# Reordering VectorE's and ScalarE's passes within a block of the scan stage

## The edit

VectorE's `attn_sec` is split into `attnp` (attn_b and its statistics) and `r2p` (r2b, its statistics and magnitude). In block b, `attnp(b - 1)` now stands between the x statistics and the casts, `r2p(b - 1)` between the casts and the scans, and the scans of b stand last. ScalarE's `ln23` is split the same way: `ln2p(b - 1)` now stands between ln1f and the gu evictions, `ln3p(b - 1)` stays behind them. TensorE's and GpSimd's lists, the buffers and all arithmetic are the same.

```diff
--- before.py
+++ after.py
@@ -475,7 +475,20 @@
                 for k in range(DT):
                     v.tensor_scalar(lbv[:, k, :], ones_ta[:], lamx[:, k:k + 1],
                                     None, op0=ALU.mult)
-                def attn_sec(b):
+                def scans_sec(b):
+                    seg = b % SEGB
+                    for k in range(DT):
+                        gcnt = DT * b + k
+                        v.wait_ge(sem("s_gu"), gcnt + 1)
+                        if b >= 2:
+                            v.wait_ge(sem("s_a2"), TPB * (b - 1))
+                        init = 0.0 if seg == 0 else ybv[(b - 1) % 2][:, k, TA - 1:TA]
+                        isc = v.tensor_tensor_scan(ybv[b % 2][:, k, :], lbv[:, k, :],
+                                                   gu_b[gcnt % 2][:], init,
+                                                   op0=ALU.mult, op1=ALU.add)
+                        inc("s_y", isc)
+
+                def attnp(b):
                     for t in range(TPB):
                         ta = TPB * b + t
                         v.wait_ge(sem("s_a2"), ta + 1)
@@ -489,6 +502,8 @@
                         v.bn_stats(bn6a[:, 6:12], attn_b[ta % 2][:, 512:1024])
                         ia2 = v.bn_aggr(bn2a[ta % 2][:], bn6a[:])
                         inc("s_st2", ia2)
+
+                def r2p(b):
                     for t in range(TPB):
                         ta = TPB * b + t
                         v.wait_ge(sem("s_t2"), ta + 1)
@@ -519,6 +534,8 @@
                         v.bn_stats(bn6[:, 6:12], x_buf[b % 2][:, t * D + 512:t * D + 1024])
                         ia0 = v.bn_aggr(bn2[ta % 2][:], bn6[:])
                         inc("s_st0", ia0)
+                    if b >= 1:
+                        attnp(b - 1)
                     for gi in range(GPB):
                         grp = GPB * b + gi
                         tt = gi // (DT // 4)
@@ -530,24 +547,16 @@
                             lTv[b % 2][:, 4 * q:4 * q + 4, 128 * tt:128 * (tt + 1)],
                             ps_t2[grp % 2][:].rearrange("p (q r) -> p q r", q=4))
                         inc("s_lte", ie)
-                    for k in range(DT):
-                        gcnt = DT * b + k
-                        v.wait_ge(sem("s_gu"), gcnt + 1)
-                        if b >= 2:
-                            v.wait_ge(sem("s_a2"), TPB * (b - 1))
-                        init = 0.0 if seg == 0 else ybv[(b - 1) % 2][:, k, TA - 1:TA]
-                        isc = v.tensor_tensor_scan(ybv[b % 2][:, k, :], lbv[:, k, :],
-                                                   gu_b[gcnt % 2][:], init,
-                                                   op0=ALU.mult, op1=ALU.add)
-                        inc("s_y", isc)
                     if b >= 1:
-                        attn_sec(b - 1)
-                attn_sec(NBLKA - 1)
+                        r2p(b - 1)
+                    scans_sec(b)
+                attnp(NBLKA - 1)
+                r2p(NBLKA - 1)
 
             @blk.scalar
             def _(a):
                 a = _Proxy(chains["a"], a)
-                def ln23(b):
+                def ln2p(b):
                     for t in range(TPB):
                         ta = TPB * b + t
                         a.wait_ge(sem("s_st2"), ta + 1)
@@ -565,6 +574,8 @@
                                            AF.Identity, bias=bias2[:],
                                            scale=rstd2c[b % 2][:, t:t + 1])
                         inc("s_t2", it2)
+
+                def ln3p(b):
                     for t in range(TPB):
                         ta = TPB * b + t
                         a.wait_ge(sem("s_st3"), ta + 1)
@@ -596,6 +607,8 @@
                                           bias=bias0s[b % 2][:, t:t + 1],
                                           scale=rstd0s[b % 2][:, t:t + 1])
                         inc("s_ln1", i1)
+                    if b >= 1:
+                        ln2p(b - 1)
                     for k in range(DT):
                         gcnt = DT * b + k
                         a.wait_ge(sem("s_u"), gcnt + 1)
@@ -606,8 +619,9 @@
                                           scale=vecs3[:, DT + k:DT + k + 1])
                         inc("s_gu", ig)
                     if b >= 1:
-                        ln23(b - 1)
-                ln23(NBLKA - 1)
+                        ln3p(b - 1)
+                ln2p(NBLKA - 1)
+                ln3p(NBLKA - 1)
 
             @blk.tensor
             def _(t):
```

## The computation

```python
def _layernorm(x, axis=-1, eps=1e-5):
    m = jnp.mean(x, axis=axis, keepdims=True)
    v = jnp.var(x, axis=axis, keepdims=True)
    return (x - m) / jnp.sqrt(v + eps)
...
def _L0_attn_ref(x, lambda_log, gamma, W_in, b_in, W_out, b_out):
    B, L, D = (32, 2048, 1024)
    u = jnp.einsum('bld,ed->ble', x, W_in) + b_in
    lam = jnp.exp(lambda_log)
    gu = gamma * u
    def step(h, gu_t):
        h = lam * h + gu_t
        return (h, h)
    _, hs = jax.lax.scan(step, jnp.zeros((x.shape[0], x.shape[2]), x.dtype), jnp.swapaxes(gu, 0, 1))
    y = jnp.swapaxes(hs, 0, 1)
    return jnp.einsum('bld,ed->ble', y, W_out) + b_out + x
...
# _L0_ffn_ref: weights quantized to three values, activations to 8 bits (both products), hidden size 4096
    h = jax.nn.gelu(_bitlinear(x, w1), approximate=False)
    return _bitlinear(h, w2)
...
x = x + _layernorm(_L0_attn_ref(_layernorm(x, axis=-1), ...), axis=-1)
x = x + _layernorm(_L0_ffn_ref(_layernorm(x, axis=-1), ...), axis=-1)
```

## Baseline

| | |
|---|---|
| Time, median of 2 (range) | 4925.04 us (4923.6 to 4926.48) |
| Profiled execution: its own time, its span | 4929.84 us, 4928.3 us |
| Busy over the span: PE, DVE, ACT, POOL | 57%, 60%, 34%, 5% |
| Scan stage (first x statistics to last r2b pass) | 540.5 to about 1964 us |
| One block of it, 1546.79 to 1591.41 us: busy PE, DVE, ACT | 27.23, 27.20, 16.33 us |
| In that block, output product, first to last matmul | 1571.69 to 1584.56 us, 12.9 us |
| In that block, the four casts to lnT, first start to last end | 1553.21 to 1557.72 us, 4.5 us |
| Granted TensorE clock, mean of the core | 0.765 |

### Profiler output for the unedited kernel

The page is one execution under the profiler, slowest core; times in us unless marked ns, Lnnn a source line. Parts: engine busy times, 40 slices in busy tenths (PEclk is TensorE's granted clock), DMA queues, the critical chain, the costliest instruction groups (busy, mean ns, idle before and its releaser), DMA issues. The chain is left out here.

```text
span 4928.3 us, 40272 instructions; the slowest of 8 cores (4861.9 to 4928.3 us)
## 1 busy us (share of the span) xinstructions
PE 2813.6 (57%) x12088; PEld 1529.5 (31%) x12088; DVE 2940.1 (60%) x2626; ACT 1673.8 (34%) x2053; POOL 224.7 (5%) x406
## 2 busy tenths in 40 slices
PE   2000465666565664355555555555555539999998
PEld 2000344444444443122222222222222214444444
DVE  5542466666556666588888888888888832222222
ACT  0000233333333333455555555555555511111111
POOL 1000000000000000000000000000000000000000
PEclk7555677677666766677777777777777769999999
DMA  7889311111111111211111111111111145556664
GB/s 224 235 226 116 120 39 48 52 52 42 44 52 52 52 39 64 98 60 60 60 60 60 60 60 60 60 60 60 60 60 60 56 137 152 152 151 153 153 154 128
DMA packets 467191, 447.31 MB, mean 91 GB/s; under 512 B 405008, under 2 KB 405008, under 8 KB 456224
## 3 DMA queue, kind: packets, MB, share of 16 engines
q0 software_dynamic: 68384, 344.04, 20.6%
q1 hardware_dynamic: 398592, 100.68, 12.2%
HBM read 193.02 MB, written 150.99 MB: 70 GB/s over the span
## 5 line engine op out<-in xcount | busy, mean ns | idle before, releaser
L836 PE MATMUL ps_h<-w1T,qdT 128*128 128x512 bf16 x4096 | 1033.6, 420 | 977.9 <-DMA qdT<-qd 977.9
L948 PE MATMUL ps_f<-w2T,qhT 128*128 128x512 bf16 x4096 | 886.7, 380 | 75.4 <-DMA qhT<-qhscr 75.4
L836 PEld LDWEIGHTS ps_h<-w1T,qdT 128*128 128x128 bf16 x4096 | 429.5, 106 | 1582.0 <-issue 1195.0
L147 ACT ACTIVATE h_b<-ps_h,zerov,g3s 128x512 f32<-128x512 f32 x512 | 398.0, 777 | 569.0 <-PE ps_h L836 569.0
L948 PEld LDWEIGHTS ps_f<-w2T,qhT 128*128 128x128 bf16 x4096 | 401.3, 98 | 560.8 <-issue 79.2
L648 PE MATMUL ps_t<-identt,ln1f 128*128 128x128 f32 x512 | 122.6, 420 | 766.1 <-ACT ln1f L147 736.7
L147 DVE BATCH_NORM_STATS2 bn<-ffn 128x6 f32<-128x512 f32 x128 | 88.8, 694 | 582.3 <-ACT ffn L147 575.4
L147 DVE TENSOR_TENSOR bh<-y0h,r16h 128x4096 bf16<-128x4096 f32 x64 | 283.2, 4426 | 209.3 <-ACT r16h L147 209.3
L147 ACT ACTIVATE y0h<-h_b,halfv,sch_all 128x4096 f32<-128x4096 f32 x64 | 243.2, 3801 | 358.5 <-DVE sch_all L147 358.5
L147 DVE TENSOR_REDUCE amh<-h_b 128x1 f32<-128x4096 f32 x64 | 282.9, 4420 | 123.5 <-ACT h_b L147 123.5
L660 PE MATMUL ps_u<-lnT,winT 128*128 128x256 f32 x2048 | 327.7, 328 | 38.4 <-DVE lnT L147 38.0
(11 more groups left out here) (109 smaller groups left out, 2512.8 us busy)
## 6 DMA issues: line engine op xcount, KB each, us to landing
wstg<-w POOLq DMA_DIRECT2D x32, 2048.0 KB, 10.8
qhscr<-qh_b POOLq DMA_DIRECT2D x64, 1024.0 KB, 5.1
x_buf<-x POOLq DMA_DIRECT2D x32, 1024.0 KB, 6.3
r2scr<-r2b POOLq DMA_DIRECT2D x64, 512.0 KB, 3.0
r2B<-r2scr POOLq DMA_DIRECT2D x64, 512.0 KB, 5.8
r2C<-r2scr POOLq DMA_DIRECT2D x64, 512.0 KB, 4.7
y<-outb POOLq DMA_DIRECT2D x64, 512.0 KB, 3.0
wstg<-w_in POOLq DMA_DIRECT2D x2, 2048.0 KB, 13.7
```

Of the source, the lines that this page charges most:

```text
L147: ins = f(*a, **k)
L836: last = t.matmul(ps_h[q % 6][:], qdTv[ta % 2][:, j, :], w1v[:, j, 512 * hs:512 * (hs + 1)], start=(j == 0), stop=(j == DT - 1))
L948: last = t.matmul(pslice, qhTv[ta % 2][:, j, :], w2v[:, j, 512 * half:512 * (half + 1)], start=(j == 0), stop=(j == HT - 1))
```

## A guess before measuring

No engine fills the scan stage; a serial loop of 44.1 us a block bounds it. New terms 12.9 + 3.4 + 4 + 10.8 + 8.5 = 39.6, taken as 39.3, save about 150 us over 31 blocks: 4775 us, range 4715 to 4840.

## Measured

Run time went down by 3.9%.

| | before | after |
|---|---|---|
| Median of all runs (range) | 4927.28 us of 10 (4902.39 to 5087.04) | 4757.75 us of 11 (4703.85 to 4871.78) |
| Ratio of after to before, 95% interval | | 0.9614 (0.957 to 0.9658) |
| Profiled execution: its own time, its span | 4929.84, 4928.3 us | 4710.99, 4709.4 us |
| One block of the scan stage, mean of 31 | 44.1 us | 37.2 us |
| Granted TensorE clock, mean of the profiled core | 0.765 | 0.786 |

What follows compares the result with a forecast made beforehand.

Steps and rivals of the forecast that it cites:

- The change removes no work; it breaks this loop: Scan stage: VectorE's passes, then the late x request and wait, form a serial 44.1 us block; the change saves 4.8 us.
- The load of x is hidden: Scan stage: the second residual sum, now ahead of eight scans, allows the next load early, hiding VectorE's 3.8 us wait.
- The new loop: Scan stage: the previous block's attention part waits for its own product; product through scans sums to 39.6 us, taken as 39.3.
- The mis-sized term: Output product after the scans, in the new loop: 12.9 us as drawn before, by the clock 9.8 to 12.9.
- A smaller miss the other way: Scans against the projection's other 32 matmuls: 4.2 us at full clock or 6.9 at half, about 3.5 around, 8.5 in all.
- The strongest way to the other side: TensorE's pauses keep half clock, product about 17 us, block some 46 us, kernel about 4985 us; no separate chance given.

## Review

### Why the prediction was right

**The main cause.** Two delays of one loop in the scan stage were taken out, about 3.4 us a block and half of the gain each. The load of x is asked for ahead of the scans and no longer waited for, and VectorE's attention passes fill the time in which it had waited for the layernorm output and its transposes. A block fell from 44.1 to 37.2 us. Moving only the attention passes gave 40.8 us a block, hiding only the load with a third buffer 40.8, the two together 37.3; taking either out of the changed kernel lengthened it to 40.9 (load late again) and 41.1 (attention passes behind the casts).

The gain does not need a faster TensorE. In the kernel with attention passes moved and third buffer, VectorE never waits for the output product, transposes and projection take what they took before, and the block is 37.3 us all the same.

**"The change removes no work; it breaks this loop": right.** VectorE's busy time is 2939.5 us against 2940.1 before. TensorE's instructions and the stages around are the same, and 215 us of the 219 by which the profiled span fell are the 31 blocks of the scan stage (1368.5 us before, 1153.6 after). The Trainium skill (Perfetto Trace Analysis, section Roofline) says that with matmul and HBM use both low a kernel is bound by stalls and dependencies; this trace agrees: over the span before no engine was busy for more than 60%, DMA moved 91 GB/s in the mean, and the change saved time without saving bytes or work.

**The load of x is hidden: right.** It was 3.8 us of VectorE's idle time in each of 31 blocks; after, VectorE waits for it once, 1.8 us. Hidden alone it was worth 3.4 us a block. Standing ahead of the scans, the residual passes also give the projection time to fill its buffers, and VectorE's waits for gu fell from 5.9 to 2.8 us in a block; but VectorE now waits 3.5 us for the output product, which takes that back. That is why the place of the residual passes was worth no more than the load: with the third buffer and the passes behind the scans a block took 37.3 us, with 5.8 us of waits for gu and none for the product; with the passes ahead of them it took 37.2. The Trainium skill (DMA: Bandwidth & Descriptors, section Rules for kernel authors) advises to issue a transfer early and to wait on it late; here the same 1 MB load, issued 12.3 us ahead of its use, no longer showed.

**The new loop runs through the output product, the second attention pass, the casts, the residual passes and the scans: right.** Forecast 12.9 + 3.4 + 4 + 10.8 + 8.5 = 39.6 us, taken as 39.3; measured 10.4 (product 9.9, with seams), 3.2, 3.8, 10.8 and 9.2, before rounding 37.5 us in one block, and 37.2 in the mean.

**The mis-sized term is the product.** It was put at 12.9 us, as drawn before, with 9.8 as its lower end and only 0.3 us of that taken into the sum. It took 9.9 us at a granted clock of 1.00 in all 32 blocks; in the block of before that was drawn, it ran at 0.73. As VectorE now waits for it, its length counts: in the kernel with the attention passes behind the casts, three products of 15.9 us in place of 9.9 lengthened the step to the next product from 40.8 to 47.4 us and more. By that, an estimate, a product of 12.9 us would have cost the changed kernel about 3 us a block, 40.2 us instead of 37.2, and some 90 us in all. So the step was right in its place and wrong in its size, and the trace before does not tell what the clock does in the new order.

What goes with it is the pause ahead of the product. TensorE had paused 3.2 us before, waiting for VectorE to read the product's buffer (ps_a); now it pauses 2.0 us, for the last scan. Behind a pause of 3.2 us no product took less than 11.4 us, in the kernel before, with the third buffer alone, or with added matmuls. Behind one of 2.0 us it took 9.9 us in 32 of 32 blocks of the changed kernel, in 30 of 32 with attention passes moved and third buffer, in 27 of 32 with the attention passes alone, but in only 14 of 32 with the load late again, where the others took 11.4 or more. So the length of the pause does not settle it by itself, and the cause of the clock's fall stays open.

A smaller miss the other way is the scans, 9.2 us for 8.5: the second half of the projection ran at 0.69 and took 5.9 us, where the forecast's two ends were 4.2 and 6.9 (the 6.9 is 32 x 0.215; with the 0.21 printed it would be 6.7). Product and scans together make 1.5 of the 2.1 us by which the block came out shorter than the 39.3 forecast; 0.4 are the attention pass and the casts, the rest lies between one block and the mean. So the time saved was some 190 us (1 - 0.9614 of 4927) where about 150 were forecast. The median of 4757.75 us lies 17 us under the 4775 forecast, and that closeness is partly luck: by the ratio it would be 4737.

**The strongest way to the other side** was that TensorE's new pause in mid projection keeps its clock at half and stretches product and projection to a block of 46 us. Half of it came about: the projection's halves stood at 0.57 and 0.69 after. It cost little, because the first half (6.6 us) runs beside 10.8 us of residual passes. The product stayed at full clock, which the forecast had not counted on.

**Open.** What transposes and projection at full clock would bring was not measured: matmuls added in the pause of the kernel before did not keep the clock up to the transposes, as 5.3 us of pause were left. No trace shows the product of the changed kernel at a lower clock either; the 3 us a block above are an estimate from another kernel.

### What to carry to other kernels

When no engine is full, follow the loop from one iteration's last wait to the next and look, for each wait, for work of another iteration in the same engine's list that is ready and can stand ahead of it. Two waits in one loop are taken out by two moves, and each can be priced alone: a further buffer for the load, one pass moved for the wait on another engine. A freed buffer's last reader sets when the next load is asked for, so its place in the list is the load's start time; here moving that reader ahead of eight scans bought what a third buffer of 8 KB a partition did. The two are not alike in what they leave: with the buffer the output product has slack, with the moved reader VectorE waits for it.

### What was not expected of the hardware

- The output product, 36 matmuls, took nearly always one of a few lengths, 9.9, 11.4, 12.9, 14.5 or 15.9 us, depending on how long the clock stood at half within it. Behind a pause of 3.2 us it took 11.4 us or more each time; behind one of 2.0 us mostly 9.9 us, but not always. The clock did not fall in the pause: in one block before, the stretch from 1571.69 to 1575.50 us stood at 0.70 in the mean and the one from 1575.50 to 1579.30, matmuls without a gap, at 0.50.
- After 7.8 us of matmuls at 1.00, a pause of 5.3 us was enough for the transposes behind it to run at 0.50. The Trainium skill (TensorE: Matmul & The Clock Gate, section Part 1: The HAM clock gate) has half rate as the state of an idle engine, and this stretch of the trace agrees. The stretch of matmuls at 0.50 in the point above does not look like it by itself: there half rate came while the engine was busy.
